# Linear-attention block: 512-token blocks, a transposed copy of x, state kept by DVE, queries times state on 32-column strips

## The edit

Blocks have 512 tokens, so a matmul of queries or keys has 512 columns, not 256. From the second block on, x arrives a second time already transposed (`x_t`); mean and reciprocal deviation go through DRAM and come back along the free dimension, GpSimd normalises the transposed x, and ScalarE writes both the full and the high part. TensorE transposes x for the first block alone. ELU+1 is `max(q + b + 1, exp(min(q + b, 0)))`, taken by VectorE straight from PSUM. The keys times values of one chunk are written to PSUM by themselves, and VectorE adds them to the block-diagonal state in SBUF (`grow_state`). Queries times state go as four matmuls of 32 weight columns in place of one of 128. TensorE's step is now one chunk: a query product, a key product, a value product, an output product, and then `attend`. The loops over chunks are unrolled on every engine. The core of the diff:

```diff
     CH = P
-    TB = 2 * CH
+    NC = T // CH
+    TB = 4 * CH
...
+    xt_blocks = x_t.rearrange("(k p) (n t) -> n p k t", p=P, t=TB)
...
+        ring = (bank[4], bank[5])
+        ctx_bank, state_bank = bank[6], bank[7]
+        turn_ctx_bank, v_bank, turn_k_bank, out_bank = bank[0], bank[1], bank[2], bank[3]
+        own = slice(KC * HV, KC * HV + GV)
...
+        def values_chunk(m):
+            if m < NC - 2 * NT:
+                return m + NT
+            if m >= NC - NT - 1 and m < NC - 1:
+                return m + 1
+            return None
...
+            def spread_stats(b):
+                sp.wait_ge(rstd_ready, b + 1)
+                sp.dma_start(stats_dram.rearrange("s (p t) -> p s t", p=P), stat[:]).then_inc(stats_stored, 16)
+                sp.wait_ge(stats_stored, 16 * b)
+                if b >= 2:
+                    sp.wait_ge(xt_ready, KC * (b - 1))
+                sp.dma_start(mr_rows[:], stats_dram.partition_broadcast(P)).then_inc(stats_loaded, 16)
...
+            def normalise_turned(b):
+                pool.wait_ge(xt_loaded, 16 * b)
+                pool.wait_ge(stats_loaded, 16 * b)
+                for k in range(KC):
+                    pool.tensor_tensor(xt[:, k], xt[:, k], mr_rows[:, 0], ALU.subtract).then_inc(xt_centred, 1)
+                    pool.wait_ge(xt_centred, KC * (b - 1) + k + 1)
+                    pool.tensor_tensor(xt[:, k], xt[:, k], mr_rows[:, 1], ALU.mult).then_inc(xt_ready, 1)
...
+            def modulate_turned(b):
+                if b > 0:
+                    act.wait_ge(v_done, NT * b)
+                for k in range(KC):
+                    if b == 0:
+                        act.wait_ge(x_turned, k + 1)
+                        source = bank[k][:]
+                    else:
+                        act.wait_ge(xt_ready, KC * (b - 1) + k + 1)
+                        source = xt[:, k]
+                    cols = (mod_cols[:, k:k + 1], mod_cols[:, KC + k:KC + k + 1])
+                    act.activation(hf[:, k], source, ACT.Identity, bias=cols[0], scale=cols[1]).then_inc(hf_ready, 1)
+                    act.activation(hh[:, k], source, ACT.Identity, bias=cols[0], scale=cols[1]).then_inc(hh_ready, 1)
+            def elu_exp(b, g, s):
+                n = 2 * KC * b + 2 * g + s
+                act.wait_ge(qk_done, n + 1)
+                if n >= 2:
+                    act.wait_ge(qk_ready, n - 1)
+                act.activation(e_part[:, s], ring[s][:], ACT.Relu, bias=neg_bqk_cols[:, s * KC + g:s * KC + g + 1],
+                               scale=-1.0).then_inc(elu_neg, 1)
+                act.wait_ge(elu_neg, n + 1)
+                act.activation(e_part[:, s], e_part[:, s], ACT.Exp, scale=-1.0).then_inc(elu_parts, 1)
...
+            def elu_max(b, g, s):
+                n = 2 * KC * b + 2 * g + s
+                dve.wait_ge(elu_parts, n + 1)
+                dve.scalar_tensor_tensor(out=qk[b % 2][:, g, s], in0=ring[s][:], scalar=bqk1_cols[:, s * KC + g:s * KC + g + 1],
+                                         in1=e_part[:, s], op0=ALU.add, op1=ALU.max).then_inc(qk_ready, 1)
...
+            def grow_state(m):
+                dve.wait_ge(state_done, m)
+                for j in range(HG):
+                    rows = slice(HD * j, HD * (j + 1))
+                    mine = state[rows, :, HV * j:HV * (j + 1)]
+                    last = dve.tensor_tensor(mine, state_bank[rows, 0:KC * HV].rearrange("p (g e) -> p g e", g=KC),
+                                             mine, ALU.add)
                 last.then_inc(state_ready, 1)
...
+            def step(m):
+                b, c = divmod(m, NT)
+                has_proj, next_v = b < NB - 1, values_chunk(m)
+                if m >= 1:
+                    context(m - 1)
+                    mask_scores(m)
+                    grow_state(m)
                 if has_proj:
+                    elu_max(b + 1, c, 0)
+                if m >= 1:
+                    ctx_low(m - 1, turn_ctx_bank)
+                if has_proj:
+                    elu_max(b + 1, c, 1)
+                else:
+                    split_block0(c)
...
+                if next_v is not None:
+                    values(next_v, ring[0] if m == 0 else v_bank if has_proj else ring[1])
+                if c == NT - 1 and b + 2 < NB:
+                    low_h(b + 2, 0)
+                if m >= 1:
+                    add_residual(m - 1, out_bank)
+                if c == NT - 1 and b + 2 < NB:
+                    for k in range(1, KC):
+                        low_h(b + 2, k)
...
-            def turn_x(m, u):
-
-                for q in range(2):
-                    for t in range(2):
-                        k = 2 * u + q
-                        last = pe.transpose((bank_c, bank_a)[u][:, q * TB + t * P:q * TB + (t + 1) * P],
-                                            xn[:, t, k * P:(k + 1) * P], ident[:])
+            def turn_x(k):
+                for t in range(NT):
+                    last = pe.transpose(bank[k][:, t * P:(t + 1) * P], xn[:, t, k * P:(k + 1) * P], ident[:])
                 last.then_inc(x_turned, 1)
...
+            def qk_product(b, g, s):
+                n = 2 * KC * b + 2 * g + s
+                if n >= 2:
+                    pe.wait_ge(qk_ready, n - 1)
+                for d in range(3 * KC):
+                    k, q = d // 3, d % 3
+                    if g == 0 and s == 0 and q == 0:
+                        pe.wait_ge(hl_ready, KC * b + k + 1)
+                        if b == 0 and k == MID:
+                            pe.wait_ge(wqkv_mid_ready, 1)
+                        elif b == 0:
+                            pe.wait_ge(wqkv_ready, k + (k < MID))
+                    last = pe.matmul(ring[s][:, :], (wqk_h, wqk_h, wqk_l)[q][:, k, s * C + g * P:s * C + (g + 1) * P],
+                                     hs[q][:, k], start=(d == 0), stop=(d == 3 * KC - 1))
+                last.then_inc(qk_done, 1)
...
+            def from_state(m):
+                b, c = divmod(m, NT)
+                pe.wait_ge(masked_ready, HG * m + HG)
+                if m > 0:
+                    pe.wait_ge(state_ready, m)
+                    pe.wait_ge(ctx_ready, m)
                 for g in range(KC):
-                    pe.matmul(bank[g // 2][:, (g % 2) * GV:(g % 2 + 1) * GV], qk[:, parity, g, 0, c * CH:(c + 1) * CH],
-                              state[:, g], start=(g % 2 == 0), stop=False, skip_group_check=True)
-
+                    to = state_bank[:, own] if g == KC - 1 else ctx_bank[:, g * GV:(g + 1) * GV]
+                    for t in range(CH // HD):
+                        rows = slice(HD * t, HD * (t + 1))
+                        pe.matmul(to[rows], qk[b % 2][:, g, 0, c * CH + HD * t:c * CH + HD * (t + 1)], state[:, g],
+                                  start=(g in (0, KC - 1)), stop=False, skip_group_check=True)
...
+            def own_context(m):
+                for n in range(H):
+                    g, j = n // HG, n % HG
+                    to, at_col = (state_bank, own.start + j * HV) if g == KC - 1 else (ctx_bank, n * HV)
+                    for t in range(CH // HD):
+                        rows = slice(HD * t, HD * (t + 1))
+                        last = pe.matmul(to[rows, at_col:at_col + HV], masked[:, g, j, rows],
+                                         v_rows[:, m % VS, n * HV:(n + 1) * HV], start=False,
+                                         stop=(n in (H - HG - 1, H - 1)), skip_group_check=True)
+                last.then_inc(context_done, 1)
...
+            def attend(m):
+                pe.wait_ge(v_ready, m + 1)
+                from_state(m)
+                own_context(m)
+                if m < NC - 1:
+                    pe.wait_ge(k_rows_ready, m + 1)
+                    add_to_state(m)
+                    if m >= 1:
+                        pe.wait_ge(x1_ready, m)
+                    later = values_chunk(m)
+                    if m == 0:
+                        pe.wait_ge(v_ready, NT)
+                    elif later is not None and m < NC - NT:
+                        pe.wait_ge(v_ready, later + 1)
+                    scores(m + 1)
...
+            def step(m):
+                b, c = divmod(m, NT)
+                has_proj, next_v = b < NB - 1, values_chunk(m)
+                if m == 0:
+                    attend(0)
+                if m == 1:
+                    pe.wait_ge(v_ready, NT + 1)
+                if has_proj:
+                    qk_product(b + 1, c, 0)
+                elif next_v is not None:
+                    pe.wait_ge(v_ready, m + 1)
+                    pe.wait_ge(qk_ready, 2 * KC * NB)
+                    v_product(next_v, ring[1])
+                if m >= 1:
+                    turn_ctx(m - 1, turn_ctx_bank)
+                if has_proj:
+                    qk_product(b + 1, c, 1)
                 else:
+                    turn_block0(c)
+                if m == 0:
+                    pe.wait_ge(qk_ready, 2 * KC + 1)
```

(278 more changed lines are left out.)

562 lines of the change are left out of this document (218 added, 344 removed).

## The program it belongs to

```python
mod = (silu(c) @ wmod)                       # six vectors of 512: sa, ca, ga, sb, cb, gb
h = layernorm(x) * (1 + ca) + sa             # x: 8192 tokens x 512, float32
q, k, v = split(h @ w_qkv.T + b_qkv)         # 16 heads of 32
qp, kp = elu(q) + 1, elu(k) + 1
kv  = cumsum over tokens of kp outer v       # 32 x 32 per head
out = (qp . kv) / (qp . cumsum(kp) + 1e-6)   # causal linear attention
x = x + ga * (out @ w_out.T + b_out)
h = layernorm(x) * (1 + cb) + sb
x = x + gb * (silu(h @ wg.T) * (h @ wu.T)) @ wd.T    # hidden width 1536, integer weights / 127
```

## Baseline

| what | value |
|---|---|
| time, median of 3 runs | 2222.46 us (2222.0 to 2224.64) |
| profiled execution, its own time | 2222.76 us, span 2221.0 us |
| TensorE (PE) busy | 2148.9 us, 97% |
| VectorE (DVE) busy | 1193.9 us, 54% |
| ScalarE (ACT) busy | 698.4 us, 31% |
| GpSimd (POOL) busy | 157.3 us, 7% |
| granted TensorE clock, mean | 0.996 |
| chain that ended last, by engine | PE 95%, DVE 2%, issue 2% |

### Profiler output for the unedited kernel

How to read it: one execution, slowest core, us unless ns; L and a number is a source line. 1 busy time by engine, 2 the same in 40 slices (tenths; PEclk the granted TensorE clock), 3 DMA queues, 4 the chain that set the end, 5 groups by cost and what they waited for, 6 DMA issues and landing times.

```text
span 2221.0 us, 53877 instructions
## 1 busy us (share of the span) xinstructions
PE 2148.9 (97%) x23012; PEld 1857.0 (84%) x23012; DVE 1193.9 (54%) x2407; ACT 698.4 (31%) x1378; POOL 157.3 (7%) x180
## 2 busy tenths in 40 slices
PE   5999999999999999999999999999999999999998
PEld 4888888888888898888878888888888888888887
DVE  7665656666666666656654444344444344443443
ACT  4533334343343343343322222222222222222221
POOL 3201101011011011010100000000000000000000
PEclk9999999999999999999999999999999999999999
DMA  6221111111111121112150111100111100111100
GB/s 233 102 70 45 60 45 64 65 45 60 55 59 60 45 69 60 45 60 70 55 173 1 39 38 38 38 30 8 38 38 38 38 17 21 38 38 38 38 7 32
DMA packets 56614, 117.20 MB, mean 53 GB/s; under 512 B 4352, under 2 KB 4352, under 8 KB 56192
## 3 DMA queue, kind: packets, MB, share of 16 engines
q1 hardware_dynamic: 53840, 105.14, 14.1%
q0 software_dynamic: 2608, 9.44, 1.3%
HBM read 81.01 MB, written 33.56 MB: 52 GB/s over the span
## 4 chain that ended last, share of the span: by engine, by line
PE 95%; DVE 2%; issue 2%; ACT 0%; DMA 0%; SPq 0%; DVEq 0%
PE bank L1260 31%; PE bank L1017 17%; PE bank L1269 16%; PE bank L1092 8%; PE bank L1025 8%; PE bank L1068 4%; PE bank L1048 3%; PE bank L1058 3%; PE bank L1034 1%; PE bank L1006 1%; PE bank L1087 1%; PE bank L1248 1%; PE bank L1078 1%; DVE qk L665 1%; DMA stage_m<-in_wmod_t 0%
## 5 line engine op out<-in xcount | busy, mean ns | idle before, releaser
L940 DVE TENSOR_TENSOR hid<-bank,sil 128x512 f32<-128x512 f32 x192 | 132.8, 692 | 584.2 <-ACT sil L608 584.2
L608 ACT ACTIVATE sil<-bank 128x512 f32<-128x512 f32 x192 | 114.8, 598 | 771.6 <-PE bank L1260 771.6
L1017 PE MATMUL bank<-hh,wqkv_h 128*128 128x256 f32 x1024 | 298.3, 291 | 6.5 <-DVE hl L660 4.4
L1269 PE MATMUL bank<-wd,hid_h 128*128 128x512 f32 x768 | 300.2, 391 | 0.2 <-DVE hid_l L945 0.2
L1260 PE MATMUL bank<-g_h,wg 128*128 128x512 f32 x768 | 300.2, 391 | 0.0
L1269 PE MATMUL bank<-wd,hid_l 128*128 128x512 f32 x768 | 299.0, 389 | 0.0
L1260 PE MATMUL bank<-g_l,wg 128*128 128x512 f32 x768 | 298.9, 389 | 0.0
L1260 PE MATMUL bank<-g_h,wu 128*128 128x512 f32 x768 | 298.8, 389 | 0.0
L1260 PE MATMUL bank<-g_l,wu 128*128 128x512 f32 x768 | 298.8, 389 | 0.0
L1017 PE MATMUL bank<-hh,wqkv_l 128*128 128x256 f32 x1024 | 291.1, 284 | 3.0 <-issue 3.0
L1017 PE MATMUL bank<-hl,wqkv_h 128*128 128x256 f32 x1024 | 290.8, 284 | 0.0
(11 more groups left out here) (126 smaller groups left out, 3344.2 us busy)
## 6 DMA issues: line engine op xcount, KB each, us to landing
xb<-in_x SPq DMA_DIRECT2D x32, 512.0 KB, 4.2
xres<-in_x SPq DMA_DIRECT2D x64, 256.0 KB, 2.9
x_dram<-xres SPq DMA_DIRECT2D x64, 256.0 KB, 2.0
x1b<-x_dram SPq DMA_DIRECT2D x16, 1024.0 KB, 7.4
out_x<-y SPq DMA_DIRECT2D x15, 1024.0 KB, 5.1
piece<-in_w_ffn SPq DMA_DIRECT2D x32, 288.0 KB, 3.0
stage_m<-in_wmod_t SPq DMA_DIRECT2D x6, 1024.0 KB, 8.0
wg<-in_w_ffn POOLq DMA_DIRECT2D x1, 3072.0 KB, 15.7
```

The costliest lines, as they stand in the source:

```text
L608: act.activation(sil[:, k % 2], bank[4 + 2 * (k % 2)][:], ACT.Silu, scale=W_SCALE)\
L940: dve.tensor_tensor(hid[:, k % 2], bank[5 + 2 * (k % 2)][:], sil[:, k % 2], ALU.mult)\
L1017: last = pe.matmul((bank_b, bank_c)[g % 2][:, s * TB:(s + 1) * TB], ws[q][:, k, s * C + g * P:s * C + (g + 1) * P], hs[q][:, k], start=(r ...
L1269: last = pe.matmul(bank[t][:], halves(hid_x[:, kf % 4, t * P:(t + 1) * P]), w_down[:, kf], start=(kf == 0 and half == 0), stop=(kf == KF - ...
```

## Expected

The prediction took TensorE to bound the attention phase (95% of the chain of waits, busy 97% of the span). Its sum: 2222 - 58 - 12 - 13 + 19 + 13 = 2171 us, range 2130 to 2225.

## Timing with the edit

Run time went up by 0.75%.

| | before | after |
|---|---|---|
| time, median | 2222.51 us | 2240.14 us (2235.77 to 2244.39) |
| ratio | 1 | 1.0075, 95% interval 1.0056 to 1.0095 |
| profiled execution, span | 2221.0 us | 2236.6 us |
| PE busy | 2148.9 us | 2120.3 us |
| mean granted TensorE clock | 0.996 | 0.984 |

The kernel became slower by 0.75%, where 2171 us, 2.3% faster, was forecast. The FFN phase takes the same time in both (1082 us from its first matmul to the end), so all of the loss lies ahead of it.

What follows compares the result with a forecast made beforehand.

Steps and rivals of the forecast that it cites:

- The work taken away: Attention phase, TensorE: 512-column query and key products save 0.88 us, dropped transposes of x 1.00 us; 58 us over 31 blocks.
- The strips of queries times state: Queries times state as four strips, three running at once: 0.3 us more per chunk, 19 us for 64 chunks.
- the strongest counter-case: Strips of queries times state do not overlap: 3.6 us for 0.90, about 2340 us; half overlap near 2222; slower overall 0.13.
- the stalls of issue before keys times values: TensorE's waits of issue ahead of the keys times values matmuls: 20.2 us, held unchanged.
- ahead of the transposes of x: TensorE's waits before the transposes of x: 12.1 us, claimed to go with those transposes.
- smaller waits: Smaller waits of the old order on TensorE: 13 us less, an estimate.
- the begin and the end: First block normalises 512 tokens, last four chunks have no projection to fill their waits: 13 us more, an estimate.
- The rivals: Set up after the measurement: strips cost the time themselves, or added DMA traffic of transposed x holds up fetches; no chance given.

## Looking back

### Why the prediction was wrong

The main cause: the change did take the work off TensorE that the prediction counted, but it joined TensorE's small attention matmuls into one longer run, in which more fetches of TensorE's own program are no longer covered. The fetches did not become more (126 before and 123 after, from 100 to 1060 us), but 62 of them start in these small matmuls where 28 did. PE's idle time from 100 to 1060 us went from 28.6 to 64.6 us, nearly all of it "issue", and the stretches at half clock in it from 1 to 12. With one query product moved into the middle of that run, for three chunks of four, and nothing else altered, the changed kernel took 2194.3 us for 2240.1.

Step by step. In each kernel the start of queries times state marks a chunk, counted from 0; from the traces (us). "Run cut" is the changed kernel with that query product moved; "unstalled" is a chunk in which no stall falls:

```
chunk           8      56     48 chunks   unstalled, per chunk   FFN starts
before        202.2  1021.5   819.2       16.5                   1139.0
after         231.3  1050.7   819.3       15.6                   1154.5
run cut       225.7  1013.9   788.2       15.6 to 16.0           1115.0
```

- The work taken away (58 us forecast: query and key products of 512 columns, no transposes of x) came out nearly so in sum. Where no stall falls, a chunk takes 15.61 us for 16.49; 0.88 us for 64 chunks is 56 us. Its parts were not right: a query and a key product take 2.96 + 2.77 = 5.73 us per chunk for 5.94, half of the gain that was counted, because the product behind the small matmuls takes 2.96 us; value products (5.44 us for 5.69 per 256 tokens) and transposes of keys (0.88 for 1.03) made up for most of it.
- The strips of queries times state (19 us more forecast) cost no work of their own: 1.04 us for 0.90, and 1.07 for 1.21 in the context that follows. They cost instructions: put alone into the kernel before they made it 39 us slower, without a longer attention block in the chain. The overlap on which the strongest counter-case turned was there; it came out slower for another reason. (That case's 2340 us holds the strips' 19 us twice: by its own terms it is 2324, and 2238 with half the overlap.)
- The step that failed: "the stalls of issue before keys times values, 20.2 us, I hold unchanged". They were read as a fixed loss, though the trace of before already showed where they come from: 20.1 of the 20.2 us were issue before keys times values, the last of three groups of small matmuls in a row. With the scores and the strips joined on, the run went from 168 to 224 matmuls, and stalls and clock ate the whole gain: from 100 to 1060 us there are 34 stalls of issue of 60 us in sum in that run, and 48 chunks took 819.2 us before and 819.3 after. Up to the FFN phase PE's waits of issue went from 33.7 to 69.4 us.
- The clock had no term at all. Behind a third of the stalls PE runs at 1.2 GHz for 3.41 us, and a product of 2.96 us takes about 4.53.
- The waits for other engines were forecast at 12 us less in sum: 12 less ahead of the transposes of x, 13 less for smaller waits (an estimate), 13 more at the begin and the end (an estimate). Up to the FFN phase PE's waits for other engines went from 31 to 39 us instead. The 12.1 us ahead of the transposes did not come back in every block; they lie in the first 100 us, 8.4 of them in one wait for the first block, and the changed kernel has that wait too, now for a block of 512 tokens (what PE waited for: us in total, times, longest us):

```profile
PE bank L1038 <- DVE xn L693: 15.2, 1, 15.2
```

- That begin and end together lost about the 13 us of the forecast is luck. After is 29.1 us behind at chunk 8, 21.9 of them by chunk 1, and gains 13.7 us back between chunk 56 and the FFN: 15.4 us lost. In these two stretches stand 17 us more of PE's idle time, stalls among it, and 12 us more lost to the clock, against 14 us of saved work.

As a sum up to the FFN, an estimate: 56 us less work, strips included (39 forecast); waits for other engines 8 us more (12 less forecast); waits of issue 36 us more (unchanged forecast); time at half clock, 13.7 us before and 68.3 after, of which half is lost, 27 us more (no term in the forecast). That is 15 us more; 15.5 were measured.

The rivals fell on runs. Extra DMA traffic does not hold up the fetches: with queries times state in one piece the changed kernel ran 13 chunks at 82 GB/s without one stall of issue and 11 chunks at 78 GB/s with a stall in each, and the kernel before with the strips alone had its 33 stalls at 57 GB/s. What stays open is why some stalls are followed by the slow clock and others of the same length are not: the kernel before had 22 stalls above 0.4 us from 100 to 1060 us and one stretch at half clock, the changed one 36 and 12. Open, too, is what sets where in a step the fetches start.

### What to carry to other kernels

Where "issue" stands before small matmuls, look in the DMA records for a packet of the engine's instruction queue 2 to 3 us before the engine goes on, and price a change by the length of its unbroken runs of small instructions as well as by their work. Splitting a matmul into strips, or moving two groups of small matmuls next to each other, can cost more than it saves although every instruction is as fast as before; here twelve 512-column matmuls between the groups covered enough fetches to bring 46 us back. Where a kernel waits on nothing but issue, try the order first.

### What was not expected of the hardware

- Where TensorE stalls on a fetch of 16 KB of its program, it goes on only 2.2 to 3.0 us after the fetch starts, and in the changed kernel it had run dry at most 1.8 us after the start. When a step of PE was 512 instructions, two blocks, the stalls came in every step for some 450 us and then stayed away for 200 us.
- Idle gaps of 1.4 to 2.7 us among small matmuls were followed by a clock at half, though only 12 of the 36 gaps above 0.4 us were; all 12 half-clock stretches of the changed kernel from 100 to 1060 us began within 2 us of the end of one.
- Four strips of 32 weight columns ran at 1.04 us where one piece took 0.90, and the strips that followed were 0.14 us shorter: 2.11 us in sum either way.
